# Leaving out repeated semaphore waits in TensorE's queue of a six-layer transformer kernel

## What was changed

145 waits of TensorE's queue are left out over the 12 units. In `project_qk` the chunks k = 1, 2, 3 no longer wait for the staged input, 48 waits. `project_v` loses the wait for the layer state (20) and, in the second tile of a layer, the wait for its weights (12). `attend` loses two waits for the evacuated values (24), `out_proj` one in each odd unit (6), `ffn_gates` one in each odd unit (6), `ffn_linear` two in every unit (24), and `ffn_out` one in odd units (5). Matmuls, their order, and all other engines' queues are the same. In each case a wait that stays, earlier in TensorE's queue or in the producer of what TensorE still waits for, includes the one left out.

```diff
         def project_qk(n, k):
             layer = n // 2
-            if layer == 0:
+            if k == 0 and layer == 0:
                 pe.wait_ge(loaded["wraw"][0], 64)
                 pe.wait_ge(x0_low, n + 1)
                 pe.wait_ge(x0_high, n + 1)
-            else:
+            elif k == 0:
                 pe.wait_ge(x_staged, n - 1)
             if layer and n % 2 == 0:
                 pe.wait_ge(split_done[k], layer)
...
         def project_v(n, s):
             layer, t = n // 2, n % 2
-            pe.wait_ge(loaded["wv"][layer % 2], 32 * (layer // 2 + 1))
-            if n >= 2:
-                pe.wait_ge(state_ready, n - 1)
+            if t == 0:
+                pe.wait_ge(loaded["wv"][layer % 2], 32 * (layer // 2 + 1))
...
             if g == 0:
-                pe.wait_ge(v_evac[0], n + 1)
-                pe.wait_ge(v_evac[1], n + 1)
                 pe.wait_ge(ve_dma[t], N_VE * (n // 2 + 1))
                 pe.wait_ge(shifted_down[1], 2 * n + 2)
...
             if g == 0:
-                pe.wait_ge(loaded["wo"][layer % 2], 32 * (layer // 2 + 1))
+                if n % 2 == 0:
+                    pe.wait_ge(loaded["wo"][layer % 2], 32 * (layer // 2 + 1))
...
         def ffn_gates(n):
             keep_busy(n, 4)
-            pe.wait_ge(loaded["w1"][n // 2 % 2], 32 * (n // 4 + 1))
             pe.wait_ge(f_norm, n + 1)
             if n % 2 == 0:
+                pe.wait_ge(loaded["w1"][n // 2 % 2], 32 * (n // 4 + 1))
                 pe.wait_ge(column_set, n // 2 + 1)
             ffn_in(n, f_bank, DIM_INNER).then_inc(f_mm, 1)
 
         def ffn_linear(n):
-            pe.wait_ge(loaded["w1"][n // 2 % 2], 32 * (n // 4 + 1))
-            pe.wait_ge(f_norm, n + 1)
             if n:
                 pe.wait_ge(h_done, n)
...
-            pe.wait_ge(loaded["w2"][layer % 2], 16 * (layer // 2 + 1))
+            if n % 2 == 0:
+                pe.wait_ge(loaded["w2"][layer % 2], 16 * (layer // 2 + 1))
             pe.wait_ge(h_done, n + 1)
```

## The program it belongs to

```python
DIM = 128; DEPTH = 6; HEADS = 16; DIM_HEAD = 64; WINDOW = 32
DIM_INNER = int(DIM * 4 * 2 / 3)          # 341
...
qkv = x @ Wqkv                            # 128 -> 3 * 1024
q = l2norm(q) * qs; k = l2norm(k) * ksc
q, k = rotary(q), rotary(k)               # written out in the reference
sim = einsum('bhwie,bhwje->bhwij', bq, bk2) * QK_SCALE   # own window and the one before
attn = softmax(where(mask, -max, sim))
out = einsum('bhwij,bhwje->bhwie', attn, bv2) @ Wo
...
xn = layernorm(x) * g + bln
a, gate = split(xn @ W1 + b1, 2)
y = (a * gelu(gate)) @ W2 + b2
```

## Baseline

| | before |
|---|---|
| time, median of 3 | 272.24 us |
| time of the profiled execution | 270.7 us |
| span of its slowest core (cores 266.8 to 268.9) | 268.9 us |
| TensorE matmuls busy | 248.3 us, 92% |
| ScalarE busy | 194.5 us, 72% |
| VectorE busy | 191.7 us, 71% |
| GpSimd busy | 149.0 us, 55% |
| granted TensorE clock | 1.0 on every core |
| TensorE's wait for the feed-forward product (line 1433 to line 1112) | 6.6 us in 10 waits |

### Profiler output for the unedited kernel

One profiled execution on the slowest core, in us unless ns is written; L12 is line 12 of the kernel. 1 busy time (PEld: TensorE's weight loads), 2 busy tenths in 40 slices (PEclk: granted clock), 3 DMA queues, 4 the chain that ended last, 5 costly groups with the idle time before them and its releaser, 6 DMA issues.

```text
span 268.9 us, 10583 instructions; the slowest of 8 cores (266.8 to 268.9 us)
## 1 busy us (share of the span) xinstructions
PE 248.3 (92%) x4337; PEld 177.8 (66%) x4337; DVE 191.7 (71%) x386; ACT 194.5 (72%) x404; POOL 149.0 (55%) x171
## 2 busy tenths in 40 slices
PE   8998899989989988988989999899899899989784
PEld 3864355767677667667667677776786676767553
DVE  2799846958859768678689589597696795785433
ACT  3693547697796795895895986977977849749454
POOL 6500794765755844944936937657549267156000
PEclk9999999999999999999999999999999999999999
DMA  6995234170451551431441423501413401101200
GB/s 121 216 296 160 73 116 114 19 219 6 129 130 40 109 136 44 120 98 41 132 115 51 138 74 110 150 25 44 101 41 93 112 2 25 41 2 22 62 12 10
DMA packets 13999, 23.87 MB, mean 89 GB/s; under 512 B 2176, under 2 KB 6144, under 8 KB 13952
## 3 DMA queue, kind: packets, MB, share of 16 engines
q1 hardware_dynamic: 13808, 23.13, 33.3%
q10 hardware_dynamic: 144, 0.07, 0.1%
HBM read 17.47 MB, written 0.13 MB: 65 GB/s over the span
## 4 chain that ended last, share of the span: by engine, by line
PE 71%; ACT 11%; issue 7%; DVE 6%; POOL 3%; DVEq 0%; ACTq 0%; POOLq 0%
PE psum L976 15%; PE psum L1058 8%; PE psum L1036 8%; PE psum L965 7%; PE psum L1083 5%; PE psum L941 4%; PE psum L1009 4%; PE psum L943 3%; PE psum L942 3%; ACT L187 3%; PE psum L324 2%; PE psum L1067 2%; PE psum L938 2%; ACT kT L1226 2%; POOL qk L851 2%
## 5 line engine op out<-in xcount | busy, mean ns | idle before, releaser
L851 POOL TENSOR_TENSOR qk<-qk 128x512 f32<-128x512 f32 x48 | 61.4, 1280 | 34.1 <-DVE qk L1355 34.1
L1355 DVE TENSOR_TENSOR qk<-psum,tab 128x1024 f32<-128x1024 f32 x48 | 58.4, 1219 | 3.7 <-ACT sqr L1186 3.4
L874 POOL TENSOR_TENSOR qk<-qk,rn 128x512 f32<-128x512 f32 x48 | 49.1, 1043 | 9.0 <-ACT rn L1201 6.9
L844 POOL TENSOR_TENSOR wl<-wraw,wh 128x512 fp32r<-128x512 f32 x20 | 25.6, 1281 | 40.1 <-ACT wh L1171 40.1
L187 ACT ACT_TABLE_LOAD x29 | 37.2, 1283 | 1.7 <-PEq L1580 1.2
L1247 ACT COPY oT<-psum 128x512 f32<-128x512 f32 x24 | 14.1, 586 | 24.2 <-PE psum L976 23.6
L1186 ACT ACTIVATE sqr<-psum 128x512 f32<-128x512 f32 x48 | 28.5, 593 | 4.2 <-PE psum L943 2.3
L1362 DVE TENSOR_REDUCE ss<-sqr 128x8 f32<-128x512 f32 x48 | 31.4, 675 | 0.0
L1369 DVE TENSOR_REDUCE mx<-psum 128x8 f32<-128x512 f32 x24 | 16.6, 691 | 15.1 <-PE psum L1009 14.8
L976 PE MATMUL psum<-first,qk 128*128 128x128 f32 x192 | 26.3, 276 | 0.7 <-POOL qk L874 0.6
L965 PE MATMUL psum<-wv,xs 128*64 128x512 f32 x96 | 25.9, 617 | 0.1
(11 more groups left out here) (167 smaller groups left out, 494.0 us busy)
## 6 DMA issues: line engine op xcount, KB each, us to landing
wraw<-in_w_qk SPq DMA_DIRECT2D x24, 256.0 KB, 4.1
v_even<-v_odd SPq DMA_DIRECT2D x36, 130.0 KB, 2.4
wv<-in_w_v SPq DMA_DIRECT2D x12, 256.0 KB, 3.2
wo<-in_w_o SPq DMA_DIRECT2D x12, 256.0 KB, 3.2
w<-in_w SPq DMA_DIRECT2D x12, 170.5 KB, 3.2
w<-in_w SPq DMA_DIRECT2D x6, 192.0 KB, 2.8
v_even<-v_odd SPq DMA_DIRECT2D x12, 65.0 KB, 2.1
pr<-in_rope SPq DMA_DIRECT2D x1, 256.0 KB, 5.4
```

The lines of the kernel that those rows point to most:

```text
L851: nc.gpsimd.tensor_tensor(c, c, s[:, :, ::-1, :], ALU.add).then_inc(rope_added[k], 1)
L874: nc.gpsimd.tensor_tensor(h, h, w, ALU.mult).then_inc(qk_done[k], 1)
L1355: nc.vector.tensor_tensor(qk[:, k, :, :].rearrange("p w (h d) -> p w h d", d=DH), src, table, ALU.mult).then_inc(roped[k], 1)
```

## Forecast, written ahead of the run

The prediction took TensorE to bound the kernel. Gains of 0.5 us at projection chunk 3 and some 0.3 us at the feed-forward gates summed to 0.8 us, giving 271.4 us, range 269.0 to 272.8 us.

## Timing with the edit

Run time went down by 0.74%.

The changed kernel takes 271.25 us (median of 12 runs, 270.01 to 271.59), and the kernel before, timed beside it, 273.17 us (median of 12). The ratio is 0.9926, 95% interval 0.9907 to 0.9945: 0.74% or about 2.0 us faster. Measured once more in another session the same kernel gave 0.9932 (0.9905 to 0.9958).

What follows compares the result with a forecast made beforehand.

Steps and rivals of the forecast that it cites:

- TensorE bounds the kernel: Whole kernel: TensorE's matmuls busy 248.3 of 268.9 us, 71% of the chain; queue gains there shift nearly everything behind.
- The third projected chunk: First projection behind attend's four transposes: one wait left out, put at 0.05 us, 0.5 us over ten units.
- The feed-forward gates: Gates following the scores' short matmuls: one wait lost in six units, some 0.3 us gained by the same price.
- All other waits are hidden behind longer matmuls: Values, linear half, output projection and attend itself follow matmuls of 0.4 us and more: no gain.
- The waits that truly block stay: TensorE's queue: the change removes 145 waits met long before and no work; truly blocking waits remain.
- The sum of 0.8 us, 0.3%: Whole kernel: 0.5 us from projection chunk 3 plus some 0.3 us from the gates, all other waits nothing.
- Its two terms: Projection chunk 3 behind attend's transposes, 0.5 us, and the feed-forward gates behind the scores, some 0.3 us.
- The likeliest outcome by its chances, within 0.5%: Whole kernel's time: chance 0.55 for within 0.5%, against 0.33 for faster and 0.12 for slower.
- The way to slower: Inside attend: a queue with other positions may meet two more pauses without a visible releaser, up to 0.8 us each; 273.9 us.
- A rival at 7 us: TensorE's queue handles each wait at 0.05 us without overlap; 145 give 7 us, 265 us; one chance in ten.

## Afterwards

### Why the prediction was right in its range and wrong in its sum

**The main cause of the measured 0.74% is that TensorE's pauses for its own instructions fall in other places.** In the traces the queue comes in blocks of 256 instructions, each with a fetch packet of 16 KB; where a block runs out before the next is there, TensorE stands still, mostly for 0.2 to 0.9 us (means over cores). Taking 73 wait instructions out moved the block ends. With every wait left out as in the change, and only 12 or 20 instructions put ahead of the layers (warm-up matmuls split into halves), the ratio to the kernel before went from 0.9926 (0.9907 to 0.9945) to 1.0008 (0.9986 to 1.0031) and 1.0027 (0.9998 to 1.0055). The rounds of the loop in which no large pause differs take the same time in all three, within 0.03 us (a round is from one feed-forward output product to the next). Compared at equal moves, the change was worth -0.74% at 0, -0.15% at 12 (1.0008 against 1.0023) and +0.42% at 20 (1.0027 against 0.9985), with intervals of some 0.2 to 0.3% on each ratio; the mean of the three, -0.16%, is not distinguishable from nothing. The spans averaged over all cores and executions, good to some 0.15 us in a difference, have no one sign either: the change shortens them by 1.5 us at 0 and 0.8 us at 12, and lengthens them by 1.1 us at 20.

Point by point:

- *TensorE bounds the kernel, and what its queue gains shifts what is behind it.* Only half right. Attend's first half does start 58 ns earlier (850 to 792 ns from the chunk ahead), but the step behind it then stands 47 ns longer (565 to 612 ns). With attend's two waits left out alone, the kernel took 0.9981 (0.9957 to 1.0004) and its rounds without pauses were no shorter; with two waiting instructions more at each attend, those rounds were no longer. So what TensorE gained in one step did not shift what was behind it.
- *The third projected chunk, behind attend's short matmuls, gains 0.05 us a unit, 0.5 us in all.* Wrong. Its first matmul takes 0.36 to 0.44 us in the chain of waits after, as against 0.39 us, and it starts 47 ns later behind the transposes.
- *The feed-forward gates, behind the short matmuls of the scores, gain 0.05 us in six units, 0.3 us.* Wrong: 1434 ns from the gates to the next step before and after.
- *All other waits are hidden behind longer matmuls.* Right for the values (1009 ns in both) and the output projection (1927 ns in both). Wrong for the start of attend, and wrong for the feed-forward output of odd units, which the prediction did not name.
- *The waits that truly block stay.* They do, but one of them became cheaper, a saving the prediction did not have. In odd units the output product of the feed-forward waited for its weights and for the hidden values, and the second of these waits, the one that blocks, was an instruction of its own. With the first left out, the blocking one rides on the matmul's weight load, and the product starts 86 ns earlier behind the transposes of q and k (1738 to 1652 ns), 0.43 us over five units. But nothing of it was left two steps on: the transposes of the scores start 3740 ns behind the same point before and 3746 ns after. TensorE's wait for VectorE fell from 6.6 to 6.1 us in all, and one for ScalarE of 0.7 us in all came in its place (on the slowest core of each trace).
- *The sum of 0.8 us, 0.3%.* The step that failed. Its two terms measured nothing; the two places that did get closer, by 58 and 86 ns, gave it back within two steps; and two rounds free of large pauses take 37.1 us before and after. What the kernel gained, some 2.0 us, is therefore not the cost of the waits. That the time came out at 271.25 us, beside a forecast of 271.4 us, is luck: the forecast was counted from 272.24 us, and the kernel before took 273.17 us when it was timed beside the change. The likeliest outcome by its chances, within 0.5%, did not come either.
- *The way to slower: more pauses inside attend that nothing releases.* The right mechanism, taken as a risk only, and with a size (0.8 us each) that measured true (0.7 to 0.9 us for the three that before has). It should have been the first term with either sign: the three pauses of the trace before made 2.4 us, three times the whole sum.
- *A rival at 7 us, each wait at 0.05 us without overlap.* Rightly held unlikely: the 145 waits were 73 instructions, recorded with 51 ns each, and none of their time came back.

What stays open: why a fetch packet begins 1.0 us after its block's start in some places and 3.3 us in others. In the trace before, weight and value loads are in flight just ahead of the late one; that they delay it is argued, not tested. The size of the gain is not added up from pauses either. They are known from one execution of each kernel, 2.54 us before against 1.83 and 2.06 us after, and their sums follow the times only roughly: the kernel before moved by 12 had 4.2 us of them and was 0.2% slower, where the changed kernel moved by 20 with 3.5 us was 0.3% slower; and with attend's two waits alone left out there were 1.84 us, as few as in the changed kernel, and the kernel was only 0.2% faster. Forecasts by position were missed too: with those two waits put back into the changed kernel, or four put there, the ratio was to be 0.996 at most and came out at 1.0017 and 1.0008; with as many waits put back elsewhere as were taken out, the gain was to vanish, and the ratio was 0.9951. That positions decide is shown; which positions will pause could not be told ahead.

### What to carry to other kernels

A change that adds or removes instructions moves every block end behind it. Where an engine runs hundreds of short instructions in a few microseconds, look for idle time without a releaser in the middle of equal instructions, and time the change at two or three offsets (a few harmless instructions ahead of the loop) before putting a difference of half a per cent down to what was changed. A met wait has a cost where it shares its place with one that really blocks (86 ns here), but before counting on it look at where the engine next waits for another: here that wait took it all back.

### What the runs showed of the hardware

- The pauses: 256 instructions of attend take TensorE 2.80 us, and it went on 2.4 to 2.9 us after the fetch packet began, which is itself 0.8 to 3.3 us after the block's start. That left pauses of 0.2 to 0.9 us.
- Waits cost instructions by twos: 145 waits were 73 instructions (291 to 218), since one wait rides on the matmul's weight load and the others are packed into instructions of one or two.
- A wait instruction that blocks, ahead of a matmul that waits as well, cost 86 ns more than the same wait on the matmul's weight load (1738 against 1652 ns).
